# 64-dimension heads: softmax sums taken with queries on the rows, inverted as four columns, and spread over the rows by TensorE

## The chip, the cores and the metric

The kernel runs on all 8 cores of one Trainium2 chip. Each core works alone on 2 of the 16 batch items. The metric is the device time of the slowest core in microseconds (us). A time within about 0.3% of another can't be told from it by the measurements of this kernel.

## The reference, cut to what matters

Six layers follow each other, each added to x and normalised: self-attention, cross-attention with 64-dimension heads, a linear layer, self-attention, cross-attention, and a mixture of experts. The change is in the second one only. Its inputs are x of 256 rows and a context of 1601 rows, both 128 wide, and it has 16 heads of 64 dimensions:

```python
q = (x @ Wq).reshape(B, N, 16, 64).transpose(0, 2, 1, 3)
k = (context @ Wk).reshape(B, M, 16, 64).transpose(0, 2, 1, 3)
v = (context @ Wv).reshape(B, M, 16, 64).transpose(0, 2, 1, 3)
sim = jnp.einsum('bhid,bhjd->bhij', q, k) * 64 ** -0.5
attn = jax.nn.softmax(sim, axis=-1)
out = jnp.einsum('bhij,bhjd->bhid', attn, v)
return out.transpose(0, 2, 1, 3).reshape(B, N, 1024) @ Wo + bo
```

The softmax needs, for each head and query, the sum of 1601 exponentials. The kernel applies the sum last: it divides the weighted values by it.

## The kernel before

`wide_attention` is the stage in question, from 139 to 530 us of the span. It works in **units**: a unit is one pair of heads (`HB` = 2) of one batch item, so there are 2 x 8 = 16 units, numbered 0 to 15 here in order of time (unit 5 is pair 5 of batch item 0, unit 8 is pair 0 of batch item 1). The keys are cut into `KT` = 13 tiles of 128 keys (65 in the last), the 256 queries into `QT` = 2 tiles of 128.

In a unit, for each of the 13 key tiles:

- TensorE makes the transposed scores (keys on the rows, 2 x 256 queries on the columns; L1380 and L1381), two tiles ahead at most (`psB`).
- ScalarE takes the exponential into `P`, one of 8 buffers (L1483).
- GpSimd adds the tiles elementwise into `acc` (128 x 512; L1546, L1549). In units 14 and 15 VectorE adds every other tile into `acc_dve` instead (L1641, L1644).
- TensorE multiplies the values with the exponentials and accumulates in `psO` (L1393), in bursts of two or three key tiles. Each head fills 64 of the 128 rows of `psO`.

Ahead of its time, each unit also makes the row maxima of the unit two places on: TensorE writes 16 chunks of scores (`("A", ...)`, L1359) in turn into two PSUM banks, and VectorE reduces each (L1581). TensorE may not write chunk n before VectorE has reduced chunk n-2, so these two engines run at most two chunks apart. Between the chunks stand the making of keys (`("K", ...)`, L272 on TensorE, L300 on ScalarE, L324 on VectorE), values (`("V", ...)`, L281, L304) and queries (L366, L406, L407).

When a unit is over, its 13 tiles are summed elementwise but not yet over the 128 rows. That is what the step `("FG", p)` of the next unit does. TensorE multiplies a 128 x 64 matrix of ones with `acc` (L1406), which gives each head's sums on all 64 rows of that head. VectorE inverts the 128 x 256 result from PSUM into `rsum` (L1606), and multiplies it with `oT`, ScalarE's copy of `psO` (L1491), into `ON` (L1608; the trace calls this tile queries_apart). At the end of a batch item `("EW",)` multiplies `ON` with `wo` (L1415).

What order things have: `units(p, b)` is a list written out by hand, `spread` puts the score chunks between the other steps, and `share` deals the list out over the 13 key tiles. All engines walk the same list. For VectorE `delayed` moves each chunk one place forward, past the step before it. `FG` stands in the middle of the other steps. The list `post` has what follows the last unit. Three PSUM banks go round among all steps that need one (`plan`). A step's `begin` waits until the bank's former user has read it, `take` until TensorE has filled it, and `after` until a given step's bank is free again. ScalarE's `copy_out`, which overwrites `oT`, waits for the last `FG`.

A float32 matmul appears in the trace as two MATMUL records and two LDWEIGHTS records, so `FG`'s two matmuls are 4 records. Transposes appear as one.

## Time and profile before

| | |
|---|---|
| median of 3 runs | 889.03 us (887.49 to 889.76) |
| the profiled execution | 887.22 us |
| its span, slowest core (core 1) | 885.4 us |
| spans of all cores | 882.5 to 885.4 us |
| TensorE busy (matmul) | 745.4 us, 84% of the span |
| VectorE busy | 643.6 us, 73% |
| ScalarE busy | 546.1 us, 62% |
| GpSimd busy | 410.4 us, 46% |
| mean granted TensorE clock of the cores | 0.933 to 0.940 |

The span runs from the first to the last instruction of a core, and 1.8 us of the execution lie around it. Busy shares are means over stages with different limits, so what follows is read from the 64-dimension stage alone. In the timeline and in the tables a matmul's record ends later than the engine could start the next one: records of 256 fp16 columns last 0.27 us and start 0.11 us apart. An idle time of TensorE shown behind such a record is therefore short of the real gap by about 0.17 us.

### The profile page before, as it was taken

The page shows a single profiled execution, that of the slowest core. Times are in us where ns is not written, and L with a number is a line of the kernel's source. Part 1 is how long each engine was busy: PE and PEld are TensorE (multiplying, and loading weights), DVE is VectorE, ACT ScalarE, POOL GpSimd, SP SyncE. Part 2 cuts the span into 40 slices and gives each one's busy share as a digit, 9 for nine tenths or more (in the row PEclk, how much of TensorE's full clock was granted, in tenths as well). Part 3 has the DMA queues.
Part 4 walks back from the last instruction along what each step waited for, and adds up shares of the span by engine and source line. Part 5 has one row for each costly group of instructions (what it writes and reads, how often), then busy time and mean ns, then how long its engine had stood idle before and what let it go on. Part 6 is the DMA issues. An engine that isn't in the chain of part 4 may idle for free. (4 is left out here: it accounts for less than half of the span.)

```text
span 885.4 us, 16135 instructions; the slowest of 8 cores (882.5 to 885.4 us)
## 1 busy us (share of the span) xinstructions
PE 745.4 (84%) x5660; PEld 360.5 (41%) x5660; DVE 643.6 (73%) x1349; ACT 546.1 (62%) x1030; POOL 410.4 (46%) x353
## 2 busy tenths in 40 slices
PE   2677875898889999999979965895899999998795
PEld 1333431344444555655535643442233333332342
DVE  2666867788887888788875747886887888981334
ACT  2244672477778788688758401590277777677694
POOL 4613430566666666666667724643022226300363
PEclk9989995899999999999999986897599999999798
DMA  6010102000000000000000001100010002100000
GB/s 178 21 33 6 29 1 73 1 1 1 1 1 1 1 1 1 1 1 1 1 1 1 15 2 37 25 2 12 1 34 29 28 28 60 37 1 1 1 1 12
DMA packets 17518, 15.14 MB, mean 17 GB/s; under 512 B 4596, under 2 KB 13558, under 8 KB 17438
## 3 DMA queue, kind: packets, MB, share of 16 engines
q1 hardware_dynamic: 14800, 11.65, 4.7%
q10 hardware_dynamic: 2638, 2.46, 1.0%
q8 instruction: 45, 0.74, 0.3%
q14 instruction: 35, 0.29, 0.1%
HBM read 12.27 MB, written 0.26 MB: 14 GB/s over the span
## 5 line engine op out<-in xcount | busy, mean ns | idle before, releaser
L1549 POOL TENSOR_TENSOR wide_acc<-wide_acc,exps 128x512 f32<-128x512 f32 (+1 forms) x164 | 209.4, 1277 | 91.9 <-ACT exps L1483 79.8
L1024 ACT ACTIVATE exps<-banks 128x512 f32<-128x512 f32 (+1 forms) x272 | 154.7, 603 | 108.8 <-PE banks L936 106.8
L1581 DVE TENSOR_REDUCE wide_mpart<-banks 128x1 f32<-128x400 f32 (+1 forms) x256 | 138.6, 572 | 49.1 <-PE banks L1359 37.4
L1483 ACT ACTIVATE exps<-banks 128x512 f32<-128x512 f32 (+1 forms) x208 | 122.2, 597 | 71.6 <-PE banks L1381 59.9
L1113 DVE TENSOR_REDUCE cross_mpart<-banks 128x1 f32<-128x400 f32 (+1 forms) x256 | 132.3, 568 | 31.7 <-PE banks L913 28.1
L1393 PE MATMUL banks<-exps,values 128*64 128x256 f32 (+1 forms) x832 | 111.4, 392 | 0.0
L1359 PE MATMUL banks<-keys,wide_Q 128*128 128x400 f16 (+1 forms) x256 | 85.6, 356 | 28.6 <-DVE wide_mpart L1581 20.9
L1380 PE MATMUL banks<-wide_Q,keys 128*128 128x256 f16 (+1 forms) x416 | 103.5, 276 | 3.5 <-ACT exps L1483 1.9
L1381 PE MATMUL banks<-wide_Q,wide_whole 128*128 128x256 f16 (+1 forms) x416 | 103.3, 276 | 0.0
L913 PE MATMUL banks<-keys,queries_apart 128*128 128x400 f16 (+1 forms) x256 | 84.6, 365 | 12.7 <-PEq L866 8.6
L936 PE MATMUL banks<-queries_apart,keys 128*128 128x512 f16 (+1 forms) x208 | 79.8, 391 | 5.7 <-DVEq L1138 2.8
L480 POOL TENSOR_TENSOR keys<-cross_raw,cross_hi 128x512 f16<-128x512 f32 (+1 forms) x32 | 30.2, 946 | 115.6 <-ACT cross_hi L473 115.2
L324 DVE TENSOR_TENSOR keys<-banks,keys 64x512 f16<-64x512 f32 (+1 forms) x128 | 73.4, 573 | 13.1 <-ACTq L301 9.6
L300 ACT ACTIVATE keys<-banks 64x512 f16<-64x512 f32 (+1 forms) x128 | 63.9, 499 | 27.1 <-PE banks L272 25.6
L1501 ACT ACTIVATE wide_whole<-keys 64x512 f16<-64x512 f16 (+1 forms) x128 | 68.7, 537 | 6.8 <-PEq L866 4.1
L949 PE MATMUL banks<-exps,values 128*32 128x256 f32 (+1 forms) x832 | 67.5, 397 | 0.0
L1393 PEld LDWEIGHTS banks<-exps,values 128*64 128x64 f32 (+1 forms) x832 | 51.4, 136 | 36.6 <-issue 19.1
L1359 PEld LDWEIGHTS banks<-keys,wide_Q 128*128 128x128 f16 x256 | 23.7, 98 | 82.8 <-DVE wide_mpart L1581 56.5
L281 PE MATMUL banks<-wide_wv_parts,contextT 128*128 128x512 f16 (+1 forms) x156 | 44.2, 395 | 10.0 <-DVEq L1150 3.3
L1380 PEld LDWEIGHTS banks<-wide_Q,keys 128*128 128x128 f16 (+1 forms) x416 | 41.5, 100 | 25.4 <-ACT exps L1483 6.9
L913 PEld LDWEIGHTS banks<-keys,queries_apart 128*128 128x128 f16 x256 | 22.9, 99 | 70.5 <-DVE cross_mpart L1113 48.3
L1381 PEld LDWEIGHTS banks<-wide_Q,wide_whole 128*128 128x128 f16 (+1 forms) x416 | 41.5, 100 | 15.6 <-issue 0.5
(232 smaller groups left out, 1163.4 us busy)
## 6 DMA issues: line engine op xcount, KB each, us to landing
moe_whole<-in_moe_w SPq DMA_DIRECT2D x16, 256.0 KB, 3.2
wide_whole<-in_ctx ACTq DMA_DIRECT2D x1, 768.0 KB
wide_whole<-in_ctx SPq DMA_DIRECT2D x1, 768.0 KB
wide_whole<-in_wide_wk ACTq DMA_DIRECT2D x1, 512.0 KB, 5.9
wide_whole<-in_wide_wv ACTq DMA_DIRECT2D x1, 512.0 KB, 8.4
queries_apart<-room SPq DMA_DIRECT2D x32, 16.0 KB, 1.8
room<-in_wide_wq SPq DMA_DIRECT2D x1, 512.0 KB, 4.1
wide_wo<-in_wide_wo SPq DMA_DIRECT2D x1, 512.0 KB, 4.1
```

The lines of the kernel that those rows point to most:

```text
L324: nc.vector.tensor_tensor(K1[o, u[1] % 4, i, a:z], M(b, u)[r, 0:z - a], K1[r, u[1] % 4, i, a:z], ALU.subtract)
L913: last = nc.tensor.matmul(out[:, 0:z - a], QZ[:, par, 4 * g + j, t * 128:t * 128 + 128], KO[:, par, g, a:z], start=True, stop=True, skip_g ...
L936: nc.tensor.matmul(psB[0:kn[kt], i], KO[:, par, g, kt * 128:kt * 128 + kn[kt]], QZ[:, par, 4 * g + 2 * i:4 * g + 2 * i + 2, :], start=True ...
L1024: nc.scalar.activation(P[0:kn[kt], (g * STEPS + s) % 8].rearrange("p j q -> p (j q)"), psB[0:kn[kt], s % 2], ACT.Exp, scale=SCALE).then_in ...
L1113: nc.vector.tensor_reduce(mpart[:, t, j, part:part + 1], k.ps[:, score_banks[ch % AB], 0:cuts[part + 1] - cuts[part]], AX.X, ALU.max).then ...
L1359: nc.tensor.matmul(k.ps[:, SCORE_BANKS[ch % AB], 0:z - a], Q1[:, p % 4, i, t * 128:t * 128 + 128], K1[:, p % 4, i, a:z], start=True, stop= ...
L1380: nc.tensor.matmul(out, K1[:, p % 4, i, ks], Q1[:, p % 4, i, :], start=True, stop=False, skip_group_check=True)
L1381: last = nc.tensor.matmul(out, K2[:, p % 2, i, ks], Q2[:, p % 4, i, :], start=False, stop=True, skip_group_check=True)
L1393: last = nc.tensor.matmul(psO[i * DQ:(i + 1) * DQ, 0:S], V[0:kn[t], t, (2 * p + i) * DQ:(2 * p + i + 1) * DQ], P[0:kn[t], (p * KT + t) % 8 ...
L1483: nc.scalar.activation(P[0:kn[t], (p * KT + t) % 8].rearrange("k i q -> k (i q)"), psB[0:kn[t], (p * KT + t) % 2], ACT.Exp, scale=SCALE).t ...
L1549: nc.gpsimd.tensor_tensor(out[0:kn[t]], out[0:kn[t]], exps_of(p, t)[0:kn[t]], ALU.add).then_inc(p_summed, 1)
L1581: nc.vector.tensor_reduce(mpart[:, t, 1 - i, part:part + 1], k.ps[:, SCORE_BANKS[ch % AB], 0:cuts[part + 1] - cuts[part]], AX.X, ALU.max). ...
```

## The change

The sums are taken the other way round. `FG` now makes `acc` the stationary operand, 128 queries at a time, and multiplies it with one column of ones: four matmuls of one column each, (2 heads) x (2 query tiles), which give 128 x 4 sums with the queries on the rows. VectorE inverts these four columns into the new tile `sums_inverse` (`turned`). A new step `FR`, two places later in the list, spreads them: for each head and query tile TensorE takes the column of inverses, repeated 64 times, as the stationary operand and the identity as the moving one, which gives each query's inverse on the 64 rows of its head (4 matmuls of 128 columns). VectorE multiplies `oT` with this result straight from PSUM; `rsum` is gone. ScalarE's `copy_out` and TensorE's `EW` now wait for `FR`.

```diff
         if not (first and p == 0):
-            u.insert(len(u) // 2, ("FG", p))
+            at = len(u) // 2
+            u[at:at] = [("FG", p)]
+            u[at + 2:at + 2] = [("FR", p)]
...
-    post = mixed([("FG", 0)] + [u for e in ends for u in e], others[5:])
+    post = mixed([("FG", 0), ("FR", 0)] + [u for e in ends for u in e], others[5:])
...
                         for i in range(HB):
-                            for a in parts:
-                                last = nc.tensor.matmul(M(b, u)[i * DQ:(i + 1) * DQ, 0:S], ones[:], a[:, (u[1] - 1) % 2, i * S:i * S + S],
-                                                        start=(a is acc), stop=(a is parts[-1]), skip_group_check=True)
+                            for t in range(QT):
+                                at = i * S + t * 128
+                                for a in parts:
+                                    last = nc.tensor.matmul(M(b, u)[:, i * QT + t:i * QT + t + 1], a[:, (u[1] - 1) % 2, at:at + 128], ones[:],
+                                                            start=(a is acc), stop=(a is parts[-1]), skip_group_check=True)
+                        last.then_inc(filled(b, u), 1)
+                    elif u[0] == "FR":
+                        pe.wait_ge(inverse_ready, G + 1)
+                        begin(pe, b, u)
+                        for t in range(QT):
+                            for i in range(HB):
+                                last = nc.tensor.matmul(M(b, u)[i * DQ:(i + 1) * DQ, t * 128:t * 128 + 128],
+                                                        turned[:, i, t:t + 1].to_broadcast([128, DQ]), ident[:],
+                                                        start=True, stop=True, skip_group_check=True)
                         last.then_inc(filled(b, u), 1)
...
                     if u[0] == "FG":
+                        take(dve, b, u)
+                        nc.vector.reciprocal(turned[:].rearrange("p i t -> p (i t)"), M(b, u)[:, 0:HB * QT]).then_inc(freed(b, u), 1)
+                        dve.drain().then_inc(inverse_ready, 1)
+                    elif u[0] == "FR":
                         dve.wait_ge(ot_ready, G + 1)
                         take(dve, b, u)
-                        nc.vector.reciprocal(rsum[:], M(b, u)[:, 0:S])
-                        dve.drain()
-                        nc.vector.tensor_tensor(ON[:, gp, :], oT[:], rsum[:], ALU.mult)
+                        nc.vector.tensor_tensor(ON[:, gp, :], oT[:], M(b, u)[:, 0:S], ALU.mult)
                         dve.drain().then_inc(freed(b, u), 1)
```

The order on TensorE around `FG` in unit 2, before (L1359 are the score chunks, L1380 and L1381 the transposed scores, L1393 the weighted values, L272 a part of the keys; x2 counts the matmuls):

```order
L1359 MATMUL banks<-keys,wide_Q 128x400
L1406 MATMUL banks<-wide_acc,wide_ones 64x256 x2
L1380 MATMUL banks<-wide_Q,keys 128x256
L1381 MATMUL banks<-wide_Q,wide_whole 128x256
L1380 MATMUL banks<-wide_Q,keys 128x256
L1381 MATMUL banks<-wide_Q,wide_whole 128x256
L1393 MATMUL banks<-exps,values 64x256 x4
L1359 MATMUL banks<-keys,wide_Q 128x400 x2
```

The same place now, up to the new step (the lines have moved by 2; L1410 is `FG`, L1418 is `FR`):

```order
L1361 MATMUL banks<-keys,wide_Q 128x400
L1410 MATMUL banks<-wide_ones,wide_acc 128x1 x4
L1382 MATMUL banks<-wide_Q,keys 128x256
...
L1395 MATMUL banks<-exps,values 64x256 x4
L1361 MATMUL banks<-keys,wide_Q 128x400
L272 MATMUL banks<-contextT,wide_wk_parts 128x512 x3
...
L1361 MATMUL banks<-keys,wide_Q 128x400
L1361 MATMUL banks<-keys,wide_Q 128x401
...
L1395 MATMUL banks<-exps,values 64x256 x4
L1361 MATMUL banks<-keys,wide_Q 128x400
L1418 MATMUL banks<-identity,wide_sums_inverse 64x128 x4
```

`FG` stays where it was, and `FR` comes four score chunks behind it. The order on VectorE at the same place before:

```order
L1581 TENSOR_REDUCE wide_mpart<-banks 128x1 x3
L1606 RECIPROCAL wide_rsum<-banks 128x256
L1608 TENSOR_TENSOR queries_apart<-wide_oT,wide_rsum 128x256
L1581 TENSOR_REDUCE wide_mpart<-banks 128x1 x2
L324 TENSOR_TENSOR keys<-banks,keys 64x512 x2
L1581 TENSOR_REDUCE wide_mpart<-banks 128x1 x3
L324 TENSOR_TENSOR keys<-banks,keys 64x512 x2
```

and now (L1594 are the maxima, L1618 is the inversion, L1623 the multiplication):

```order
L1594 TENSOR_REDUCE wide_mpart<-banks 128x1 x3
L1618 RECIPROCAL wide_sums_inverse<-banks 128x4
L1594 TENSOR_REDUCE wide_mpart<-banks 128x1
L324 TENSOR_TENSOR keys<-banks,keys 64x512 x2
L1594 TENSOR_REDUCE wide_mpart<-banks 128x1 x3
L1623 TENSOR_TENSOR queries_apart<-wide_oT,banks 128x256
L1594 TENSOR_REDUCE wide_mpart<-banks 128x1
L324 TENSOR_TENSOR keys<-banks,keys 64x512 x2
```

The multiplication has moved behind four maxima, and one part of the keys stands one maximum earlier. On TensorE behind the last unit, before (L612 belongs to the next stage):

```order
L612 MATMUL banks<-room 32x64 x32
L1406 MATMUL banks<-wide_acc,wide_ones 64x256
L1406 MATMUL banks<-keys,wide_ones 64x256
L1406 MATMUL banks<-wide_acc,wide_ones 64x256
L1406 MATMUL banks<-keys,wide_ones 64x256
L1415 MATMUL banks<-wide_wo,queries_apart 128x128 x16
L612 MATMUL banks<-room 32x64 x32
```

and now (L1428 is the multiplication with `wo`):

```order
L1410 MATMUL banks<-wide_ones,wide_acc 128x1
L1410 MATMUL banks<-wide_ones,keys 128x1
...
L1418 MATMUL banks<-identity,wide_sums_inverse 64x128 x4
L612 MATMUL banks<-room 32x64 x32
L1428 MATMUL banks<-wide_wo,queries_apart 128x128 x16
```

There are 8 one-column matmuls here, 4 from each of the two sums, and a step of the next stage has come between `FR` and the multiplication with `wo`.

## Rows read from the trace of the kernel before

**Rows 1.** Stretch, length, busy us of PE, PEld, DVE, ACT, POOL, clock: units 3, 8.
```profile
224.60:246.70 22.10, 19.73 (x141) 10.72 (x140) 18.65 (x35) 16.84 (x32) 15.13 (x13) 1.00 0.01 1
...
338.10:360.30 22.20, 21.91 (x155) 12.03 (x154) 19.66 (x37) 18.72 (x36) 15.27 (x13) 1.00 0.01 2
```

**Rows 2.** TensorE's waits in units 1-4, 5-11, 12-13, 14-15: total us, times, longest.
```profile
PE banks L1359 <- DVE wide_mpart L1581: 8.7, 16, 1.2
...
PE banks L1359 <- DVE wide_mpart L1581: 2.8, 7, 0.7
...
PE banks L1359 <- DVE wide_mpart L1581: 4.2, 4, 1.8
...
PE banks L1380 <- ACT exps L1483: 1.1, 3, 0.6
```

**Rows 3.** Timeline around `FG` of unit 1: start us, us, engine, line, xrecords [idle].
```profile
186.91 0.34 PE L1359 MATMUL banks<-keys,wide_Q 128*128 128x400 f16 x1 [0.45 <-DVE wide_mpart L1581]
...
187.18 0.65 PE L1406 MATMUL banks<-wide_acc,wide_ones 128*64 128x256 f32 x4
...
187.76 0.28 PE L1380 MATMUL banks<-wide_Q,keys 128*128 128x256 f16 x1
...
188.31 1.08 PE L1393 MATMUL banks<-exps,values 128*64 128x256 f32 x8
...
189.32 0.52 PE L1359 MATMUL banks<-keys,wide_Q 128*128 128x400 f16 x2
```

**Rows 4.** Small matmuls in the timeline; the clock around L1786; weight loads of L1415.
```profile
825.59 1.87 PE L1786 MATMUL banks<-moe_sw,moe_xT 128*128 128x8 f32 x8 [0.69 <-ACT moe_xT L1851]
827.32 2.29 PE L1804 MATMUL banks<-moe_x_parts,room 128*128 128x512 f16 x5
...
824.00:827.50 3.50, 2.81 (x13) 2.34 (x13) 0.86 (x2) 1.08 (x2) 0.00 (x0) 0.50 0.02 5
...
L1415 PEld LDWEIGHTS banks<-wide_wo,queries_apart 128*128 128x128 f32 x32 | 3.7, 192 | 0.0
...
297.20 0.28 PE L1367 MATMUL banks<-identity,wide_MX 128*128 128x128 f16 x2
```

**Rows 5.** VectorE's groups by line and shape: xcount | busy us, mean ns | idle before.
```profile
L1606 DVE RECIPROCAL wide_rsum<-banks 128x256 f32<-128x256 f32 x16 | 28.0, 1749 | 1.7 <-PE banks L1406 1.7
...
L1608 DVE TENSOR_TENSOR queries_apart<-wide_oT,wide_rsum 128x256 f32<-128x256 f32 x16 | 12.4, 775 | 1.6 <-issue 0.4
...
L1585 DVE TENSOR_REDUCE wide_mfull<-wide_mpart 128x4 f32<-128x16 f32 x13 | 2.2, 170 | 1.3
...
L1613 DVE TENSOR_TENSOR wide_y<-banks,wide_bo 128x256 f32<-128x256 f32 x1 | 0.4, 415 | 0.0
```

**Rows 6.** Timeline: what follows the inversion in units 3, 9, 12 and 13.
```profile
237.93 0.34 PE L1359 MATMUL banks<-keys,wide_Q 128*128 128x400 f16 x1 [1.01 <-DVE wide_mpart L1581]
...
381.61 0.82 PE L1359 MATMUL banks<-keys,wide_Q 128*128 128x401 f16 x2 [0.69 <-DVE wide_mpart L1581]
...
447.12 0.34 PE L1359 MATMUL banks<-keys,wide_Q 128*128 128x400 f16 x1 [1.77 <-DVE wide_mpart L1581]
...
462.34 0.34 PE L1359 MATMUL banks<-keys,wide_Q 128*128 128x401 f16 x1 [1.09 <-DVE wide_mpart L1581]
```

**Rows 7.** Timeline behind the last unit (first row: `EW` of batch item 0).
```profile
360.10 3.74 PE L1415 MATMUL banks<-wide_wo,queries_apart 128*128 128x128 f32 x32
...
511.73 0.66 PE L1406 MATMUL banks<-wide_acc,wide_ones 128*64 128x256 f32 x4 [0.74 <-POOL wide_acc L1549]
...
512.95 1.76 DVE L1606 RECIPROCAL wide_rsum<-banks 128x256 f32<-128x256 f32 x1 [0.86 <-PE banks L1406]
...
515.30 5.25 PE L1415 MATMUL banks<-wide_wo,queries_apart 128*128 128x128 f32 x32 [2.48 <-DVEq L1609]
```

**Rows 8.** Stretches as in rows 1: just before and in the last L1415.
```profile
511.00:515.00 4.00, 1.09 (x8) 0.51 (x8) 3.00 (x3) 0.00 (x0) 3.01 (x2) 0.98 0.00 0
515.00:517.00 2.00, 1.70 (x8) 1.70 (x9) 0.22 (x1) 0.00 (x0) 0.00 (x0) 0.50 0.00 0
```

More of the change, by code:

```diff
@@ L1321, in wide_attention @@
         mfull = sb("mfull", [128, QT, HB])
-        ones = sb("ones", [128, DQ])
+        ones = sb("ones", [128, 1])
         oT = sb("oT", [128, S])
-        rsum = sb("rsum", [128, S])
+        turned = sb("sums_inverse", [128, HB, QT])
         y = sb("y", [128, QT, 128])
@@ L1334, in wide_attention @@
         p_summed, d_summed = sem("exps_summed"), sem("exps_summed_by_vector")
-        mx_ready, ot_ready, k2_ready = sem("max_ready"), sem("oT_ready"), sem("k2_ready")
+        mx_ready, ot_ready, k2_ready, inverse_ready = sem("max_ready"), sem("oT_ready"), sem("k2_ready"), sem("sums_inverse_ready")
         x1_ready, x2_ready, ve_ready, rstd_ready = sem("x1_ready"), sem("x2_ready"), sem("var_ready"), sem("rstd_ready")
@@ L1404, in end @@
                         for i in range(HB):
-                            for a in parts:
-                                last = nc.tensor.matmul(M(b, u)[i * DQ:(i + 1) * DQ, 0:S], ones[:], a[:, (u[1] - 1) % 2, i * S:i * S + S],
-                                                        start=(a is acc), stop=(a is parts[-1]), skip_group_check=True)
+                            for t in range(QT):
[12 more added lines that the diff above has]
+                                                        start=True, stop=True, skip_group_check=True)
                         last.then_inc(filled(b, u), 1)
                     elif u[0] == "EW":
-                        after(pe, b, ("FG", 0))
+                        after(pe, b, ("FR", 0))
                         pe.wait_ge(w_ld, 16 * len(loads))
@@ L1443, in unit @@
                         max_rows(b, b * 8 + p + 1, u)
-                    elif u[0] in ("FG", "EW", "FT", "FW"):
+                    elif u[0] in ("FG", "FR", "EW", "FT", "FW"):
                         end(b, b * 8 + p - 1, u)
@@ L1489, in copy_out @@
                     if not (b == 0 and p == 1):
-                        after(act, b if p else b - 1, ("FG", (p - 1) % 8))
+                        after(act, b if p else b - 1, ("FR", (p - 1) % 8))
                     nc.scalar.activation(oT[:], psO[:, 0:S], ACT.Copy).then_inc(ot_ready, 1)
@@ L1652, in unit @@
                         add_max(b, (p + 1) % 8, u)
-                    elif u[0] in ("FG", "EW", "EN", "FW", "FN"):
+                    elif u[0] in ("FG", "FR", "EW", "EN", "FW", "FN"):
                         end(b, b - 1, b * 8 + p - 1, (p - 1) % 8, u)
```

## The prediction

> **What bounds the kernel now.** The change touches one stage of the six, so the page's shares over the span decide nothing. I cut the 64-dimension stage into its units at each unit's first exponential and read the busy time of each. Two kinds show [rows 1]. Unit 3, like units 1 to 4, has TensorE busy for 19.73 of 22.10 us and VectorE for 18.65. Neither is full, and yet each waits for the other. Unit 8, like units 5 to 11, has TensorE busy for 21.91 of 22.20: it holds the pace, with VectorE at 19.66 beside it. Next come TensorE's own waits for maxima [rows 2]: 8.7 us in units 1 to 4, 2.8 in 5 to 11, 4.2 in 12 and 13, and in 14 and 15 (no score chunks) only 1.1, for exponentials. The modelled matmul ends hide about 0.17 us in each of these waits, so the real gaps are 8.7 + 16 x 0.17 = 11.4, 2.8 + 7 x 0.17 = 4.0 and 4.2 + 4 x 0.17 = 4.9 us. The question is what a change is worth that takes work from VectorE and gives work to TensorE, when TensorE is the fuller engine but partly waits for VectorE.
>
> **Cost on TensorE.** FG now: the chunk ahead of it starts at 186.91 and holds the engine for 0.17 us (400 columns), and the matmul behind it starts at 187.76, so FG takes 0.68 us of the engine [rows 3]. In this are a gap of 0.10 us on the way into the 64-column form and a gap on the way out.
>
> New FG: four float32 matmuls of one column, 8 pairs of a 128-column load and a matmul. The nearest row is L1786, float32 with 128 stationary columns and 8 moving: its 8 records start at 825.59 and the next matmul at 827.32, so one each 0.216 us. The clock was 0.50 there, so at full clock one each 0.108 us [rows 4]: FG costs 8 x 0.108 = 0.86 us. Lower bound: the two fp16 transposes of L1367 are over in 0.28 us together; one alone would last about 0.22 (L1380's 256 columns last 0.28, and 128 fewer take 0.05 off), so they start 0.06 us apart, which gives 0.45 us. Upper bound: loads that don't overlap at all, at L1415's mean of 192 ns, give 1.54 us [rows 4]. I take 0.86, as its row has the same shape but for 8 columns instead of 1.
>
> FR: L1393 has the same form (64 stationary columns, float32, the two heads in turn), 8 records with 256 columns. From 188.31 to 189.32 they hold the engine for 1.01 us, and 0.10 us goes ahead of them [rows 3]. FR has 8 records with 128 columns. With 256 columns four records more cost 1.08 - 0.65 = 0.43 us (L1393 against L1406), so 8 records have 0.86 us of columns in them and 0.25 of gaps. Half the columns: 0.43 + 0.25 = 0.68 us. If loads or halves stood in each other's way, at most the old 1.11 us.
>
> A sum of 0.86 + 0.68 - 0.68 = **0.86 us more on TensorE per unit**.
>
> The Trainium skill, "TensorE: Matmul & The Clock Gate", Back-to-back issue gap, says that in a real stream of load and matmul pairs the spacing is set by both, and gives about 81 ns at 128 columns. L1367's 60 ns doesn't bear this out for fp16 [rows 4]. By the page, an estimate for FR's 8 pairs is 0.65 us where I have 0.43, or 0.22 us more per unit.
>
> **Saving on VectorE.** The inversion falls from 1749 ns to that of four columns. No row shows it; the nearest is L1585, four columns out, with 170 ns [rows 5]. Bounds are 0.1 and 0.34 us, and neither matters. The multiplication falls from 775 ns to about 415, as L1613, which also reads one operand from PSUM, takes [rows 5]. So VectorE has 1.75 + 0.78 - 0.17 - 0.42 = **1.94 us less per unit**.
>
> **What the saving is worth.** Only where TensorE waits for it. In unit 3 the chunk that needs the first maximum behind the multiplication starts at 237.93, after 1.01 us of idle time [rows 6], a gap of 1.18 with the hidden part. Units 1 to 4 all show this wait, and their other waits (some 6.7 us) lie elsewhere: ahead of the inversion, or at the unit's end, behind keys. VectorE has idled in between and has no backlog left from the inversion. Units 1 to 4: 4 x (0.86 - 1.18) = -1.3 us.
>
> Units 5 to 11: VectorE is a chunk or two behind from the inversion on and catches up slowly. In unit 9 the wait comes 5.5 us later (0.69 idle, [rows 6]), and VectorE is busy without a break in between. I let all of 4.0 us go: 7 x 0.86 - 4.0 = +2.0 us.
>
> Units 12 and 13: the waits behind the two inversions are 1.77 and 1.09 [rows 6], 3.2 us with the hidden parts: 2 x 0.86 - 3.2 = -1.5 us.
>
> Units 14 and 15: FG in unit 15 adds two sums, 16 pairs. Some 2.2 us more work. Unit 14's falls on the waits for exponentials [rows 2]. At the end of unit 15 the sums wait for GpSimd's last addition, not for TensorE [rows 7]. Left over: +0.3 us.
>
> Behind the last unit all is in a chain. From 511.73, TensorE's sums take 1.22 us, the inversion 1.76, the rest until L1415 0.59 [rows 7]: 3.57 us. After: 16 x 0.108 + 0.3 (the last result's way) = 2.0, inversion and hand-overs 0.4, FR 0.43 + 0.2 = 0.6. Then L612, about 1.0 us, is in front of L1428 on TensorE, and covers the multiplication's 0.42: 4.0 us, +0.4.
>
> **New waits.** FR waits for the inverses. In units 1 to 13 four score chunks stand between, and TensorE can't start the third of these before VectorE has done a maximum that stands behind the inversion, so FR's wait is over when it is reached. Behind it in the queue are the transposed scores, and ScalarE behind those. In units 14 and 15 there is no such cover, some 0.3 us each, which I count in the 0.3. VectorE reads FR's result a chunk later, so it doesn't wait. ScalarE's copy, which now waits for FR, comes a unit later. FR also moves keys and values one or two places back; the next unit's first chunk needs the last keys, some 2.5 us later, and they take 0.9.
>
> **Sum.** -1.3 + 2.0 - 1.5 + 0.3 + 0.4 = -0.1 us on the profiled execution's 887.22 us (span 885.4, 1.8 around it), which is 1.81 below the median. On the median: 889.03 - 0.1 = **888.9 us**.
>
> **Rivals.**
>
> *The clock at the end.* L1415 takes 3.74 us with its clock at full level and 5.25 the second time [rows 7], where the granted clock is 0.50 (1.2 GHz), after a stretch in which TensorE was busy for 1.09 of 4.00 us [rows 8]. FG and FR now fill some 2 us of that stretch. If the clock stays up, L1428 takes 1.5 us less: 887.4. The Trainium skill, same page, Part 1 (the clock gate), says that activity releases the throttle; by that rule this happens. Chance 0.12.
>
> *Faster: the freed 1.94 us also take away waits that I left standing.* Of gaps of 11.4 + 4.9 = 16.3 us in units 1 to 4, 12 and 13, I count 7.9. The other 8.4 are waits for VectorE too. For: VectorE's slack per unit rises from 3.5 to 5.4 us. Against: it idles between the inversion and those waits. If half goes, -4.2: 884.7. It decides from 2.6 us on. Chance 0.22.
>
> *Slower: the waits in the full units stay.* In units 5 to 11 the steps that FR pushes back bunch up at the unit's end, where VectorE has keys and maxima back to back, and the 4.0 us of gaps reappear there; of the 4.7 us in units 1 to 4 half does. That makes +6.4: 895.3. It decides once 2.8 of the 11.9 us that I let go stay. For: TensorE is at 21.91 of 22.20 us, and nothing hides an added 0.86. Against: VectorE has more slack than the bunching costs. Chance 0.18.
>
> *Slower by the page's spacing.* FR's pairs are held apart by their loads, because half the moving columns no longer cover them. The most it can cost is the 0.43 between FR's two bounds; half of that is 15 x 0.22 = +3.2: 892.1. The page above gives the same 0.22, as an estimate. Chance 0.06.
>
> *The change doesn't do what it says:* FR's wait holds TensorE in each unit, at 0.2 to 0.5 us. Excluded by the order for 13 units; in the rest it is counted.
>
> **Numbers.** The forecast has 0.42, the clock 0.12, faster 0.22, slower 0.18, the page's spacing 0.06. The bounds of FG (-0.41 and +0.68 us in the 11 units from 5 on, where nothing hides it) give -4.5 and +7.5. The range leaves out the outer part of these: **883 to 895.5 us**. About 0.3% (2.7 us) is what a measurement of this kernel can tell from no change. Faster by more than that 0.24, within it 0.52, slower 0.24.
>
> **What would show it.** In the profile of the changed kernel: FG's 8 records 0.108 us apart; FR's slot 0.68 us; the inversion near 0.17 and the multiplication near 0.42 us; TensorE's waits for maxima down from 8.7 to about 4.7 us in units 1 to 4 and near zero in 5 to 11; units 5 to 11 longer by 0.3 us each on average, units 1 to 4 shorter by 0.3, unit 12 by 1; L1428 starting 4.0 us behind FG, with its clock read. The prediction is wrong if the one-column matmuls cost more than their loads, or if units 5 to 11 take all of the 0.86 us.

## The result and the profile after

The changed kernel took 893.9 us, median of 4 runs (893.4 to 895.0), beside 889.03 us for the kernel before. The ratio is 1.0068, 95% interval 1.005 to 1.0087: slower by 0.7%, some 5 to 6 us. The profiled execution's spans are 887.5 to 893.2 us by core. The forecast was 888.9 us and "no change that can be measured" as the likeliest case. The time lies inside the range given, and on the side that had 24% of the chance.

The operations first. The view is the list of groups by line and shape, of the changed kernel, core 1 (columns: busy us, mean ns of one, idle time before).

```profile
L1410 PE MATMUL banks<-wide_ones,wide_acc 128*128 128x1 f32 x128 | 16.5, 244 | 1.6 <-POOL wide_acc L1562 1.6
...
L1410 PEld LDWEIGHTS banks<-wide_ones,wide_acc 128*128 128x128 f32 x128 | 16.0, 191 | 3.3 <-POOL wide_acc L1562 2.9 <-issue 0.4
...
L1623 DVE TENSOR_TENSOR queries_apart<-wide_oT,banks 128x256 f32<-128x256 f32 x16 | 6.7, 420 | 3.0 <-PE banks L1418 2.6
...
L1618 DVE RECIPROCAL wide_sums_inverse<-banks 128x4 f32<-128x4 f32 x16 | 2.8, 174 | 2.9 <-PE banks L1410 2.9
```

The inversion takes 174 ns and the multiplication 420, where [rows 5] had 1749 and 775. On TensorE the timeline of unit 1 has both steps:

```profile
186.25 0.95 PE L1410 MATMUL banks<-wide_ones,wide_acc 128*128 128x1 f32 x8
187.06 0.27 PE L1382 MATMUL banks<-wide_Q,keys 128*128 128x256 f16 x1
...
191.75 0.34 PE L1361 MATMUL banks<-keys,wide_Q 128*128 128x400 f16 x1
192.03 0.66 PE L1418 MATMUL banks<-identity,wide_sums_inverse 128*64 128x128 f32 x8
192.62 0.28 PE L1382 MATMUL banks<-wide_Q,keys 128*128 128x256 f16 x1
```

`FG` starts at 186.25 and the next step at 187.06: 0.81 us for 8 records (0.86 forecast). The chunk ahead of `FR` starts at 191.75 and holds the engine for 0.17 us. The next step starts at 192.62, so `FR` takes 0.70 us (0.68 forecast). So every price of an operation was right, and the time was still not. What was wrong is what these prices are worth in each unit.

**The waits.** The view of waits of TensorE, changed kernel, core 1, for units 1 to 4, 5 to 11, 12 and 13, 14 and 15 (columns as in [rows 2]):

```profile
PE banks L1382 <- issue: 3.1, 4, 0.8
PE banks L1361 <- DVE wide_mpart L1594: 1.8, 4, 0.5
...
PE banks L1361 <- DVEq L325: 2.1, 2, 1.4
PE banks L1361 <- DVE wide_mpart L1594: 1.2, 4, 0.3
...
PE banks L1361 <- DVE wide_mpart L1594: 2.5, 4, 1.0
...
PE banks L1382 <- ACT exps L1496: 1.3, 1, 1.3
```

In units 1 to 4 the waits for maxima fell from 8.7 to 1.8 us, where 4.7 was forecast. But 3.1 us of a kind that the kernel before doesn't have there stand beside them: idle time of 0.8 us in each unit ahead of a transposed score, for which the view names no other engine ("issue"). That the two add up to 4.9, near the forecast, is a coincidence. In units 5 to 11 the waits for maxima fell from 2.8 to 1.2 us, but 2.1 us of a new kind stand beside them: waits for L325, the last piece of the keys. These are the starts of units 10 and 11. In 14 and 15 the wait for exponentials is 1.3 us where it was 1.1: nothing has been hidden in it.

**The units.** From here on the measure is the length of each unit, first exponential to first exponential. A value is the median of the cores, minus the same for the kernel before, each from the one profiled execution of its kernel; where a value repeats over all cores it is good to about 0.05 us. "End" runs from the last exponential to the first score chunk of the next stage, "rest" behind that. The column of fr_no_push is read on cores 0 to 3, since the other die ran at a lower clock in its profiled execution, as one die did in four of its seven runs; all ratios are of undisturbed runs alone.

| us | forecast | after | order_only | relief_only | cost_only | cost_relief | fr_no_push | hybrid |
|---|---|---|---|---|---|---|---|---|
| units 1-4 | -1.3 | -0.6 | +5.3 | -3.4 | +2.9 | +0.2 | -1.0 | -0.9 |
| 5-9 | +2.0 | +0.5 | +2.3 | -1.4 | +3.1 | +3.1 | +1.0 | 0.0 |
| 10, 11 | (5-11) | +3.0 | +2.8 | -0.3 | +1.5 | +1.5 | +1.8 | 0.0 |
| 12 | -1.5 | -0.1 | -0.5 | -1.8 | -0.3 | -0.9 | 0.0 | 0.0 |
| 13 | (12, 13) | +0.9 | +0.1 | +0.4 | +0.9 | +2.8 | +1.4 | 0.0 |
| 14, 15 | +0.3 | +2.2 | -0.4 | 0.0 | +2.7 | +2.7 | +4.6 | 0.0 |
| end | +0.4 | -0.2 | -1.3 | -3.6 | +0.9 | -1.3 | -0.9 | -1.6 |
| rest | 0 | +0.6 | -1.4 | -0.3 | -1.5 | -1.4 | -0.2 | -1.2 |

Against the forecast, units 10 and 11 and units 12 to 15 together are about 7 us too long; units 5 to 9 and the end give a little back. The other columns are the experiments.

### The profile page after: what moved, and what is told of

Same layout as the page of the kernel before. It is cut to its first block and busy times, and to the rows that moved or that the text cites. A ratio compares the mean times of both kernels' runs of the same rounds, so it can differ in the third digit from the quotient of the medians.

```text
span 893.2 us, 16552 instructions; the slowest of 8 cores (887.5 to 893.2 us)
## 1 busy us (share of the span) xinstructions
PE 759.5 (85%) x5860; PEld 379.5 (42%) x5860; DVE 615.3 (69%) x1349; ACT 545.9 (61%) x1030; POOL 409.3 (46%) x353
## 5 line engine op out<-in xcount | busy, mean ns | idle before, releaser
L1594 DVE TENSOR_REDUCE wide_mpart<-banks 128x1 f32<-128x400 f32 (+1 forms) x256 | 140.2, 573 | 72.9 <-PE banks L1361 61.3
L1382 PE MATMUL banks<-wide_Q,keys 128*128 128x256 f16 (+1 forms) x416 | 103.7, 277 | 5.1 <-issue 3.1
L1361 PE MATMUL banks<-keys,wide_Q 128*128 128x400 f16 (+1 forms) x256 | 87.4, 356 | 20.1 <-DVE wide_mpart L1594 10.8
L1382 PEld LDWEIGHTS banks<-wide_Q,keys 128*128 128x128 f16 (+1 forms) x416 | 42.1, 101 | 23.0 <-issue 5.6
```

Of the source, the lines that this page charges most:

```text
L1361: nc.tensor.matmul(k.ps[:, SCORE_BANKS[ch % AB], 0:z - a], Q1[:, p % 4, i, t * 128:t * 128 + 128], K1[:, p % 4, i, a:z], start=True, stop= ...
L1382: nc.tensor.matmul(out, K1[:, p % 4, i, ks], Q1[:, p % 4, i, :], start=True, stop=False, skip_group_check=True)
L1594: nc.vector.tensor_reduce(mpart[:, t, 1 - i, part:part + 1], k.ps[:, SCORE_BANKS[ch % AB], 0:cuts[part + 1] - cuts[part]], AX.X, ALU.max). ...
```

## The experiments

**1 and 2. The order alone, the saving alone.** The first has the kernel before with an empty `FR` in the list:

```diff
-            u.insert(len(u) // 2, ("FG", p))
+            at = len(u) // 2
+            u[at:at] = [("FG", p)]
+            u[at + 2:at + 2] = [("FR", p)]
```

> The kernel before, with an empty step FR in the list: nothing is computed in it, but the steps behind it stand where the changed kernel has them. In the changed kernel units 10 and 11 are 1.5 us longer each on every core, because their first score chunk waits for the last keys, which VectorE reaches late. Theory (the list, not the new work, causes this wait): both units are again about 1.5 us longer, the whole kernel about 3 us (0.3%) slower than before, and the first chunk of unit 10 shows a wait for the keys of over 1 us. Rival (the added TensorE work and the new VectorE order cause it): units 10 and 11 keep 22.5 us, the time stays within 1 us of before.

The second has only VectorE's saving:

```diff
-                        nc.vector.reciprocal(rsum[:], M(b, u)[:, 0:S])
+                        nc.vector.reciprocal(rsum[:, 0:4], M(b, u)[:, 0:4])
                         dve.drain()
-                        nc.vector.tensor_tensor(ON[:, gp, :], oT[:], rsum[:], ALU.mult)
+                        nc.vector.tensor_tensor(ON[:, gp, :], oT[:], M(b, u)[:, 0:S], ALU.mult)
```

> The kernel before, but VectorE inverts four columns only and multiplies with the sums themselves straight from PSUM, so the output is not divided by the sums. TensorE's work and the order are those of before. This prices the saving of some 1.95 us of VectorE per unit alone. By the prediction it is worth what TensorE waits for: 4.7 us in units 1 to 4, up to 4.0 in 5 to 11, 3.2 in 12 and 13, 1.6 in the chain at the end, 11 to 13 us in all (1.3%). Rival (the waits move instead of vanishing): half of it or less, and units 5 to 11 gain under 0.3 us each.

Measured: the order alone 896.12 us, ratio 1.0089 (1.0067 to 1.011); the saving alone 877.58 us, ratio 0.988 (0.986 to 0.9901).

The order alone costs +1.41 in each of units 10 and 11, nearly the +1.50 of the changed kernel, and the same wait stands at the start of unit 10 (391.39 here). So the order makes it, not the new work:

```profile
392.62 0.33 PE L1361 MATMUL banks<-keys,wide_Q 128*128 128x400 f16 x1 [1.40 <-DVEq L325]
```

The order also costs 5.3 us in units 1 to 4, which the changed kernel does not show. The timeline of order_only, unit 1, tells why: the chunks behind the old inversion now meet the keys that VectorE has to finish as well.

```profile
190.78 0.34 PE L1361 MATMUL banks<-keys,wide_Q 128*128 128x400 f16 x1 [0.66 <-DVE wide_mpart L1583]
...
192.90 0.34 PE L1361 MATMUL banks<-keys,wide_Q 128*128 128x400 f16 x1 [1.34 <-DVE wide_mpart L1583]
```

With a short inversion most of this part goes away, so parts of a change are not additive: an order can be bad for the old step and nearly harmless for the new one.

The saving alone gives 3.4 us in units 1 to 4 and 1.8 in unit 12, and 3.6 at the end, but 0.0 in units 6 to 8 and only 0.16 in each of 10 and 11. Yet the waits for maxima of unit 7 are gone from the timeline of relief_only. What stands there instead, for TensorE and ScalarE:

```profile
327.49 0.28 PE L1380 MATMUL banks<-wide_Q,keys 128*128 128x256 f16 x1 [0.84 <-ACT exps L1483]
...
326.84 0.60 ACT L1483 ACTIVATE exps<-banks 128x512 f32<-128x512 f32 x1 [0.45 <-POOL wide_acc L1549]
```

TensorE waits there for an exponential that itself waited for a GpSimd addition. In the kernel before, part of this wait was already there, and the rest was covered by the waits for maxima just ahead of it. So the 4.0 us of gaps that the forecast let go were mostly not VectorE's to give: all seven units together gain 1.7 us. That is the rival, that waits move instead of vanishing.

**3. `FR` without pushing other steps.** The changed kernel with `FR` set behind the fourth chunk after `FG`, and not counted when the list is dealt out over the key tiles:

```diff
-            at = len(u) // 2
-            u[at:at] = [("FG", p)]
-            u[at + 2:at + 2] = [("FR", p)]
+            u.insert(len(u) // 2, ("FG", p))
...
         u = spread(u, [] if last and p >= 6 else [("A", 2, c) for c in range(CA)])
+        if not (first and p == 0):
+            i = u.index(("FG", p))
+            chunks = [j for j in range(i, len(u)) if u[j][0] == "A"]
+            u.insert(chunks[3] + 1 if chunks else i + 1, ("FR", p))
```

> The changed kernel, with FR set into the list after the score chunks are spread and not counted when the list is dealt out over the key tiles, so that keys and values stand where the kernel before has them. Theory (the pushed keys cost units 10 and 11 their 3 us): both units come back to within 0.4 us of before (22.5 us), and the time is about 3 us under the changed kernel's, 0.3 to 0.4% above before. Rival (TensorE's added work shows in the full units anyway): units 10 and 11 stay over 23.3 us and the time within 1 us of the changed kernel's.

Measured: 894.55 to 895.02 us, ratio 1.0077 (1.0048 to 1.0105). The start of unit 10, changed kernel first (VectorE and TensorE), then this one:

```profile
385.93 0.47 DVE L324 TENSOR_TENSOR keys<-banks,keys 64x65 f16<-64x65 f32 x2
...
386.52 0.33 PE L1361 MATMUL banks<-keys,wide_Q 128*128 128x400 f16 x1 [1.40 <-DVEq L325]
```

```profile
383.68 0.33 PE L1368 MATMUL banks<-keys,wide_Q 128*128 128x400 f16 x1 [0.50 <-DVE wide_mpart L1601]
```

In the changed kernel VectorE begins the last keys 0.64 us after the unit has begun (385.29), and TensorE stands 1.40 us idle for them ahead of the unit's first chunk. Without the push that wait is gone, but units 10 and 11 still cost +0.91 each instead of +1.50, more than the 0.4 that the theory allowed: the rival holds, with 23.4 us a unit TensorE's added work shows there. Taking the push away is worth 0.6 us a unit. The two don't add up, though. In the changed kernel 1.29 of the +1.50 stand ahead of `FG` and 0.21 behind it; without the push it is 0.02 and 0.89. Not pushing is no cure, though: at the other end `FR` now stands where TensorE can't cover its wait, and units 13 to 15 get +6.0 instead of +3.1 (it waits 0.39 us for the inverses in unit 14 and 0.32 in unit 15). That includes half-clock stretches at 454 to 460 and 501 to 505 us.

**4. 64 columns of ones.** The changed kernel, with `FG` streaming 64 equal columns instead of one:

```diff
-        ones = sb("ones", [128, 1])
+        ones = sb("ones", [128, 64])
...
-                                    last = nc.tensor.matmul(M(b, u)[:, i * QT + t:i * QT + t + 1], a[:, (u[1] - 1) % 2, at:at + 128], ones[:],
+                                    last = nc.tensor.matmul(M(b, u)[:, (i * QT + t) * 64:(i * QT + t) * 64 + 64], a[:, (u[1] - 1) % 2, at:at + 128], ones[:],
```

> The changed kernel with 64 equal columns of ones instead of one: each of FG's matmuls streams 64 columns behind the same load of 128 columns. 64 float32 columns take 0.053 us a record, less than the 0.108 of the load, so FG should cost the same 0.86 us. In the changed kernel every core shows the low clock for about 3.4 us early in unit 13 (some 459 to 462 us), which no core showed before. Theory (FG's matmuls stream almost nothing, so the engine counts as idle): with 64 columns the low clock there is gone and unit 13 is 0.6 to 1 us shorter. Rival (the idle time around it decides): the low clock stays and unit 13 keeps its 20.6 us.

Measured: 891.94 us, ratio 1.0044 (1.0029 to 1.0059). The records are spaced as before (a pair each 0.22 us), and the units are those of the changed kernel within 0.1 us. The half-clock stretch in unit 13 stays on seven of eight cores, so the theory falls. But the end is 2.4 us shorter than in the kernel before, where the changed kernel had 0.2. The timelines of TensorE behind the last unit, changed kernel and ones64:

```profile
517.06 0.38 PE L1410 MATMUL banks<-wide_ones,wide_acc 128*128 128x1 f32 x2 [0.87 <-POOL wide_acc L1562]
...
519.33 0.66 PE L1418 MATMUL banks<-identity,wide_sums_inverse 128*64 128x128 f32 x8 [0.32 <-DVEq L1619]
...
519.91 1.44 PE L612 MATMUL banks<-room 128*32 128x64 f32 x64
...
521.28 5.09 PE L1428 MATMUL banks<-wide_wo,queries_apart 128*128 128x128 f32 x32
```

```profile
515.13 0.43 PE L1410 MATMUL banks<-wide_ones,wide_acc 128*128 128x64 f32 x2 [0.86 <-POOL wide_acc L1562]
...
518.04 1.10 PE L612 MATMUL banks<-room 128*32 128x64 f32 x64
519.07 3.84 PE L1428 MATMUL banks<-wide_wo,queries_apart 128*128 128x128 f32 x32
```

L612 takes 1.10 us instead of 1.44 and L1428 3.84 instead of 5.09. From `FG` to L1428 it is 3.94 us, against 4.22. The windows of the changed kernel around it (columns as in [rows 1]) show what stood ahead of the fall, which comes at 520.5 us, within L612:

```profile
517.00:519.00 2.00, 1.94 (x16) 1.86 (x16) 0.28 (x1) 0.00 (x0) 2.00 (x2) 1.00 0.00 0
519.00:521.28 2.28, 1.96 (x73) 1.62 (x72) 0.60 (x2) 0.00 (x0) 0.34 (x1) 0.83 0.00 0
521.28:524.00 2.72, 2.72 (x17) 2.72 (x14) 1.02 (x1) 0.00 (x0) 0.00 (x0) 0.51 0.00 0
```

Between 517 and 519 its records cover 1.94 of 2.00 us, and 1.96 of 2.28 behind that, and yet half clock (1.2 GHz) follows, on all eight cores. With 64 columns in the same records, no fall follows at this place on seven of eight cores. The Trainium skill, "TensorE: Matmul & The Clock Gate", Part 1, says that activity releases the throttle. This pair of runs agrees in so far as the clock at the end follows what TensorE does ahead of it. But the share of time in which the trace shows TensorE busy doesn't separate the two: during the sums it is 1.94 of 2.00 us here and 1.97 of 2.00 in ones64.

**5. The cost alone.** The kernel before with four one-column matmuls added behind the old `FG`:

```diff
+                        for i in range(HB):
+                            for t in range(QT):
+                                at = i * S + t * 128
+                                for a in parts:
+                                    last = nc.tensor.matmul(M(b, u)[:, S + i * QT + t:S + i * QT + t + 1],
...
```

> This is the kernel before with four one-column matmuls (eight records, a 128-column load each) behind the two matmuls of each sum of exponentials, writing columns that nothing reads; with the parts of both accumulators, the last two sums get sixteen. VectorE's work, the order of the steps and all waits are those of before, so the run carries the change's added TensorE time alone: 8 x 0.108 = 0.86 us in each unit. Theory: TensorE's time counts where it is full and is covered where something else ends the unit. So units 10, 11, 14 and 15 get +0.9 each, unit 13 +0.9 or more (its half-clock stretch may come back), units 6 to 8 stay within 0.2 (the exponentials and GpSimd's additions end them), and units 1 to 4 take +0.5 to +0.9 each, since there the maxima are late behind the long inversion and the later sums push them further. Sum of units 1 to 15 +6 to +9, ratio 1.007 to 1.011. Rival: TensorE's 0.86 us fits into its waits for maxima in units 1 to 4 and 9 as well; then only the five units 10, 11, 13, 14, 15 take +0.9 each, +4.5, ratio 1.005. Rival: the added records are spaced so that other records fill between them; then nothing moves, ratio 1.000.

Measured: 897.99 us, ratio 1.0107 (1.0085 to 1.0128). The theory fails for units 6 to 8: they get +0.90 each, not nothing. Units 10 and 11 get +0.74. Units 13 and 14 get +0.90 and +0.91, unit 15, with sixteen records, +1.79. That is 0.112 us a record, paid in full, in units where TensorE waits for exponentials. The timeline of TensorE in unit 14, kernel before and cost_only, shows what such a wait hides:

```profile
483.22 0.28 PE L1380 MATMUL banks<-wide_Q,keys 128*128 128x256 f16 x1 [0.61 <-ACT exps L1483]
...
485.62 0.28 PE L1380 MATMUL banks<-wide_Q,keys 128*128 128x256 f16 x1 [0.24 <-ACT exps L1483]
...
488.03 0.28 PE L1380 MATMUL banks<-wide_Q,keys 128*128 128x256 f16 x1 [0.24 <-ACT exps L1483]
```

```profile
490.26 0.28 PE L1380 MATMUL banks<-wide_Q,keys 128*128 128x256 f16 x1 [0.61 <-ACT exps L1489]
...
492.67 0.28 PE L1380 MATMUL banks<-wide_Q,keys 128*128 128x256 f16 x1 [0.24 <-ACT exps L1489]
...
495.07 0.28 PE L1380 MATMUL banks<-wide_Q,keys 128*128 128x256 f16 x1 [0.24 <-ACT exps L1489]
```

All three waits have the same length with 0.9 us more work ahead of them. The work stands upstream of the exponentials that the wait is for: it pushes TensorE's next scores, so ScalarE's exponentials, so the wait's end, by the same 0.9 us.

**6. Filling TensorE ahead of unit 13's sums.** The changed kernel with six matmuls that nothing reads:

```diff
                     if u[0] == "FG":
+                        if G == 12:
+                            begin(pe, b, u)
+                            for _ in range(6):
+                                nc.tensor.matmul(M(b, u)[:, 0:400], Q1[:, 0, 0, 0:128], K1[:, 0, 0, 0:400], start=True, stop=True, skip_group_check=True)
                         wait_summed(pe, G * KT + KT)
```

> This is the changed kernel with six matmuls of 400 columns in fp16 ahead of the sums of unit 13 (head pair 12), into the same bank, before TensorE waits for GpSimd's last addition; their results are overwritten. They fill the time in which TensorE stands idle there. At full clock they cost 6 x 0.17 = 1.0 us, of which the wait of about 0.6 to 1.0 us covers most. Theory: TensorE's idle time ahead of the sums of unit 13 is what lets its clock fall to half at 459 to 462 us, and unit 13 loses the 0.9 us by it. Then the half-clock stretch between 450 and 465 us is gone on most cores, and unit 13 is 0.5 to 1.5 us shorter than in the changed kernel, ratio to before 1.005 to 1.006 against 1.0068. Rival: the fall follows something else (the chip's own moment, or work earlier than the sums); then the half-clock stretch stays, and unit 13 is 0 to 0.5 us longer by the added matmuls.

Measured: 894.35 us, ratio 1.0067 (1.0051 to 1.0082), no different from the changed kernel. The windows of unit 13's start, changed kernel and warm13:

```profile
457.50:459.00 1.50, 1.12 (x10) 1.11 (x11) 1.21 (x5) 0.57 (x1) 0.33 (x1) 1.00 0.00 0
459.00:462.00 3.00, 3.00 (x16) 1.35 (x14) 0.00 (x0) 0.60 (x1) 1.26 (x1) 0.51 0.00 0
```

```profile
457.50:459.00 1.50, 1.50 (x14) 1.13 (x11) 1.32 (x4) 0.60 (x1) 0.65 (x1) 1.00 0.00 0
459.00:462.00 3.00, 3.00 (x27) 1.99 (x27) 0.37 (x3) 0.98 (x2) 1.11 (x1) 1.00 0.00 0
```

The clock of 0.51 is gone, on all eight cores, and unit 13 is 1.3 us shorter: -0.4 against the kernel before, instead of +0.9. So filling the pause takes this fall away. The pause alone doesn't make it: the kernel before has the same 0.44 us ahead of its sums and no fall in unit 13. Nor are the one-column matmuls needed for one: relief_only has the old sums and a stretch of 3.4 us there on all eight cores. But at the end the half-clock stretch, 3.4 us long in the changed kernel, is 6.8 us long on all eight cores, it starts within the one-column matmuls on core 1, and the end is 1.35 us longer. The gain was given back.

**7. Both.** 64 columns of ones and the six matmuls.

> This is the changed kernel with 64 columns of ones and the six added matmuls ahead of the sums of unit 13, both at once. Alone, the one took the half-clock stretch from the end (end 2.2 us shorter than in the changed kernel) but left that of unit 13; the other took that of unit 13 (1.3 us) but the end then ran at half clock for 7 us and was 1.35 us longer. Theory: each stretch has its own cause, the idle time just ahead of it, and the longer stretch at the end in the run with the added matmuls came because nothing had lowered and released the clock shortly before. With 64 columns the engine is busy enough at the end, so both gains stand: unit 13 -0.4 and the end about -2.4 against the kernel before, units 1 to 15 +4.7, ratio to before 1.003. Rival: the clock is owed one low stretch in this part of the program, wherever it falls; then taking away unit 13's brings it back at the end (end -0.2 or longer), and the ratio is 1.005.

Measured: 890.94 us, ratio 1.0031 (1.0019 to 1.0043), the ratio of the theory, but its end is not: the theory had -2.4, the rival -0.2 or longer, and it is -1.5. Unit 13 has -0.35. From the sums to L1428 the end stays at full clock (3.94 us, and L1428 3.84). But all eight cores have some 3 us of half clock between 523 and 531 (on core 1 from the end of a pause of TensorE of 3.3 us), where ones64 had -2.41 for the end. The intervals of this run and of ones64 overlap, so what the filling is worth on top of the 64 columns stays open. That a stretch is gone in unit 13 and a longer or new one stands some 60 to 70 us later was seen twice. The kernel before fits: it has none in unit 13, and 6.8 us behind the last unit on seven of eight cores. order_only doesn't: it has none in unit 13, and behind the last unit only 3.4 us on two cores.

**8. Cost and saving in the old order.** The edits of cost_only and relief_only together.

> This is the kernel before with both halves of the change's cost and saving but without its spreading step: four one-column matmuls added to each sum (+0.86 us on TensorE), VectorE inverts four columns only and multiplies by the sums as they lie in PSUM (1.94 us less on VectorE). The output is not divided. The order of all steps is that of before. Theory: the two halves don't simply add. Where VectorE's saving alone gave nothing (units 6 to 8, 0.0) and TensorE's cost alone gave +0.9, together they give about 0, since the saving takes the wait away into which the cost then fits. So units 6 to 8 -0.2 to +0.2 each; units 10 and 11 +0.6 to +0.9 each; unit 12 -1 to -1.8, which would show that the changed kernel's -0.05 there is the order's doing; units 14, 15 +0.9 and +1.8; sum of units 1 to 15 about +1 to +2.5, the end -2.7, ratio 0.997 to 1.001. Rival: the halves add unit by unit; then units 6 to 8 get +0.9 each, unit 12 -2.1, unit 13 +1.3, sum +4.2, ratio 1.000 to 1.003.

Measured: 894.52 us, ratio 1.0074 (1.0053 to 1.0096). My theory falls: units 6 to 8 get +0.90 each, exactly what the cost alone gives, and the wait of relief_only stands in unit 7 again:

```profile
336.83 0.28 PE L1380 MATMUL banks<-wide_Q,keys 128*128 128x256 f16 x1 [0.85 <-ACT exps L1489]
```

The rival, adding unit by unit, is right for units 6 to 8, but not for 5 (+0.1, where the sum is -0.7), 9 and 12 (-0.9 for -2.1). In unit 13 it is +2.8 for +1.3, with 7 us of half clock from 460 on five cores; the three cores without it have -0.3.

Yet the changed kernel, with the same cost and saving, takes only +0.08, -0.22 and +0.07 in units 6 to 8. The pushed steps aren't the reason, since fr_no_push leaves them in their old places and gets +0.12, +0.33 and +0.12. What it has in common with the changed kernel is that most of the added work, `FR`'s 0.70 us, stands four chunks behind `FG`, where cost_relief has all of it at `FG`. The timelines of unit 7 show what that does, fr_no_push (ScalarE and TensorE) and cost_relief (ScalarE):

```profile
325.36 1.20 ACT L300 ACTIVATE keys<-banks 64x512 f16<-64x512 f32 x2 [1.17 <-PE banks L272]
...
328.41 0.66 PE L1425 MATMUL banks<-identity,wide_sums_inverse 128*64 128x128 f32 x8
...
330.11 0.60 ACT L1503 ACTIVATE exps<-banks 128x512 f32<-128x512 f32 x1 [0.47 <-POOL wide_acc L1569]
...
330.76 0.28 PE L1389 MATMUL banks<-wide_Q,keys 128*128 128x256 f16 x1 [0.17 <-ACT exps L1503]
```

```profile
331.44 1.20 ACT L300 ACTIVATE keys<-banks 64x512 f16<-64x512 f32 x2 [1.17 <-PE banks L272]
...
336.18 0.60 ACT L1489 ACTIVATE exps<-banks 128x512 f32<-128x512 f32 x1 [0.47 <-POOL wide_acc L1555]
```

From the conversion of the keys to the late exponential ScalarE takes 4.75 us in the one and 4.74 in the other, and 4.74 in the kernel before, whether `FR` (L1425 here) stands beside it or not. So `FR` isn't upstream of this exponential. It fills 0.70 of the 0.85 us that TensorE waits for it in cost_relief, and 0.17 are left. In the changed kernel, whose ScalarE steps stand otherwise, no such wait is left in unit 7. The work at `FG` is upstream, as in experiment 5. The theory that the added work fits into a wait was thus right for `FR`; cost_relief had its work in the wrong place to show it. Whether `FR` would have fitted without VectorE's saving no run shows.

In units 10 and 11 the changed kernel stands 0.76 above the +0.74 of cost and saving. In unit 12 it stands 0.9 above them. There the loss is ahead of `FG`: 10.87 us from the unit's start, for 9.94 in the kernel before (the order alone has +0.83, fr_no_push -0.09), while the part behind `FG` is 1.0 us shorter, as in cost_relief (0.9). Two waits of the changed kernel make some 0.5 of it, 0.25 where there was none and 0.97 where there were 0.70:

```profile
433.29 0.46 PE L1443 MATMUL banks<-wide_wf,wide_x1T 128*128 128x128 f32 x2 [0.25 <-DVEq L325]
...
442.34 0.34 PE L1361 MATMUL banks<-keys,wide_Q 128*128 128x400 f16 x1 [0.97 <-DVE wide_mpart L1594]
```

Without the push unit 12 is no better in sum (+0.02): there the unit loses behind `FG`, where a chunk waits 1.09 us for maxima.

**9. The new way only where it pays.** Head pairs 0 to 3 and 15 are summed and inverted in the new way, with 64 columns of ones and `FR` without the push; all others in the old way:

```diff
+    NEW = [0, 1, 2, 3, 15]
...
+        if b * 8 + p - 1 in NEW:
+            i = u.index(("FG", p))
+            chunks = [j for j in range(i, len(u)) if u[j][0] == "A"]
+            u.insert(chunks[3] + 1 if chunks else i + 1, ("FR", p))
```

> This is a kernel that makes the reference's output: the new way for the sums of head pairs 0 to 3 (in units 1 to 4) and 15 (the end of the attention), with 64 columns of ones and the spreading step placed behind the fourth chunk of maxima without moving other steps; the old way for head pairs 4 to 14. Theory: each place keeps what it showed by itself. Units 1 to 4 are 0.14 to 0.44 us shorter each (some -1.0 in sum), the end is 2.4 us shorter (full clock at L1428, and the inversion of 1.75 us gone from the chain), and all other units are as in the kernel before: -3.4 us, ratio 0.996, about 885.5 us. Rival: what the units gain is given back behind them, since the clock falls at other places when the schedule shifts by a microsecond; then the units 12 to 15 differ from before by a microsecond or more either way and the ratio is 0.998 to 1.002. Rival: the end's gain is lost because the rest behind it waits for transfers; then the end is -2.4 and the rest +2.

Measured: 886.95 us, median of 13 runs, beside 888.78; ratio 0.998 (0.9962 to 0.9999). Units 5 to 15 are those of the kernel before to 0.01 us, units 1 to 4 give -0.9 as expected, the end -1.6 instead of -2.4. This kernel beats the changed one. Against the kernel before it is 0.2% faster where 0.4% was expected, less than the 0.3% that can be told.

## Why the prediction was wrong

*The prices of the operations: right.* `FG` 0.81 us (0.86), `FR` 0.70 (0.68), the inversion 0.174 (0.17), the multiplication 0.420 (0.42). The row with the same shape and 8 columns (L1786, [rows 4]) was the one to take for a matmul of one column: it fits that the 128-column load sets the pace, since 64 moving columns take the same time. The rival by which `FR`'s loads hold its pairs apart fell with these rows.

*Units 1 to 4, "4 x (0.86 - 1.18)": sign right, size off.* -0.14 each for -0.33. The saving alone gives -0.84 each and the cost alone +0.72. The wait behind the multiplication did go, but 0.8 us of TensorE's idle time in each unit now stands ahead of a transposed score (L1382, "issue" in the view of waits above). Without the push of the other steps it is -1.0 in sum, so the push makes half of this miss.

*Units 5 to 11, "I let all of 4.0 us go": failed.* The term was +2.0 and the run shows +3.5. The saving alone, which tests just this, brought 1.7 us and not 4.0. A wait for exponentials, behind it a GpSimd addition, was late next and took the place of the one removed. That the sum isn't further off is luck: in units 6 to 8 `FR` hid in a wait for exponentials, where the forecast had counted its 0.68 us in full.

*New waits, "the next unit's first chunk needs the last keys, some 2.5 us later, and they take 0.9": failed in units 10 and 11.* It was worked out for a unit with a plain end. The chunk waits 1.40 us in unit 10. The order alone shows the same wait. By the run without the push, it costs 0.6 us each, 1.2 in all.

*Units 12 and 13, -1.5: failed, +0.85.* In unit 12 the wait of 1.77 did go (the saving alone gives -1.8, with the cost -0.9), but the pushed steps cost 0.9 us ahead of `FG`, at a place where the forecast had looked for no wait. In unit 13 the forecast's own terms, 0.86 - 1.26 = -0.4, are what the run with the filled pause shows; on top came 1.3 us of half clock. The forecast looked for the clock at the end only.

*Units 14 and 15, "Unit 14's falls on the waits for exponentials": failed, by 1.9 us.* +0.97 and +1.25 for +0.3 in both. A wait hides work only if the work isn't upstream of what is waited for. With `FG`'s added records alone, units 14 and 15 got +0.91 and +1.79.

*The end: +0.4 forecast, -0.2 measured.* `FG` to L1428 took 4.22 us for 4.0; 0.3 of it is L612 at falling clock. On core 1, from which the forecast was made, the end is +0.35, as forecast. But core 1 was the exception in the kernel before: it had 3.4 us of half clock in the last L1415, and the other seven cores 6.8. The timeline of core 0:

```profile
514.31 6.74 PE L1415 MATMUL banks<-wide_wo,queries_apart 128*128 128x128 f32 x32 [2.47 <-DVEq L1609]
```

In the changed kernel L1428 took 5.1 us, with 3.4 us of half clock on all eight cores. So of the rival "the clock at the end stays up" a part happened on seven cores: half of the low stretch went. That the rest goes too is what the 64 columns bring, and it is worth 2.2 us beyond the changed kernel, where the whole rival was priced at 1.5.

*The rivals.* The slower one had its mechanism (steps pushed to the unit's end, keys and maxima back to back) and its place (units 5 to 11); it was worth 1.2 us in 10 and 11, not 6.4, and the rest of the loss came from terms it did not name. Its time, 895.3, is near 889.03 x 1.0068 = 895.1 (the median measured is 893.9), on other grounds. The faster one, freed VectorE time taking more waits away, fell: the saving alone gives 6.5 us in units 1 to 15, the cost alone takes 10.7.

## What to carry to other kernels

Before a cost is counted as hidden in a wait, follow what the wait is for back to its start: if the added work stands upstream of it, the wait moves along and hides nothing. The same work placed where the wait doesn't depend on it can vanish, as `FR`'s 0.70 us did in units 6 to 8. Before a wait is let go, look for what ends just after it on the other engines, since two waits a microsecond apart may be one wait with two causes. And price an inserted step's push on the others unit by unit, not at a typical one; where a list is dealt out by position, even an empty step can cost more than the work it is for.

## What the runs showed of the hardware that I had not expected

- A float32 matmul with a 128-column load takes the same slot with 1, 64 or 128 moving columns: a pair of records each 0.22 us at full clock (`FG` of the changed kernel, of ones64, and L1415). With 8 columns it was 0.43 us at half clock.
- Behind the last unit TensorE's clock fell to half 1.5 us after 2 us of one-column matmuls, with 1.94 of those 2.00 us shown as busy, on all eight cores. With 64 columns in the same slots it stayed up on seven of eight. The wider moving operand cost no time of its own and made the end 2.2 us shorter.
- With one half-clock stretch removed (unit 13), the next one some 60 us later was 6.8 us long instead of 3.4, on all eight cores. In relief_only a stretch of 27 us began at 512 us (core 1), also on all eight. Why is not settled.
- VectorE's multiplication with one operand in PSUM took 0.42 us, all 16 alike. With both in SBUF five of the 16 took 0.42 to 0.43 us too, and the others up to 1.52 (0.775 on average). What held these up no run shows.
